# Attention heads normalised in transposed layout, by a partition shuffle of the denominator

## Chip, cores and metric

The kernel runs as one program on the 8 cores of one Trainium2 chip, two images of the batch of 16 on each core, without exchange between the cores. Its time is device microseconds of the slowest core; lower is better.

## What is computed

A convolutional recurrence over image rows and an orthogonal mixing layer come first (about 50 us of the kernel, not touched here). Then tokens (256 per image, 96 channels) pass twice through attention and a gated mixture of four experts:

```python
x = _L0_conv_ref(x, ...)                          # recurrence over 16 rows
x = x + _L1_conv_ref(_gn(x), L1_conv_Vv, L1_conv_Vh)
t = _to_tokens(x)
t = t + _L2_attn_ref(_ln_t(t), ...)               # 6 heads of 16, causal
t = t + _L2_ffn_ref(_ln_t(t), ...)                # 4 experts, 2 kept, HID = 384
t = t + _L3_attn_ref(_ln_t(t), ...)
t = t + _L3_ffn_ref(_ln_t(t), ...)
```

Each attention is softmax(q k^T) v per head, heads side by side, times an output matrix `wo` plus its bias.

## The kernel before

Engines run five programs written out by hand, tied by semaphores; nothing reorders them, so each engine does its work in the order of the code. `l` is the layer (0, 1), `b` the image of the core (0, 1), `h` the head, `g` a group of three heads, `t` or `k` a tile of 128 tokens. Each image owns four PSUM banks (`own_bank(b, 0..3)`).

Scores are kept transposed (keys on partitions), so `probs_T` needs no transposition. ScalarE takes the exponentials (`exp`), GpSimd clears the masked triangle (`causal`), and `weighted_values(l, b, g)` multiplies `vals` by `probs_T` on TensorE. `vals` has 32 columns per head: 16 values, a 1 at column D = 16, and zeros. The result has three heads of a group on 96 partitions, 32 each, and tokens along the columns: partitions 0 to 15 of a head hold its weighted values, partition 16 its denominator. Up to here nothing is divided. Then, per layer and image:

1. `copy_pv` (ScalarE, L446) copies 96x512 out of PSUM into `pv_sb`.
2. `transpose_pv` (TensorE, L756) turns it into four 128x96 blocks with tokens on partitions.
3. `normalise_heads` (VectorE, L1121) takes the reciprocal of the 12 denominators of a token row and multiplies; the result is `heads`.
4. `transpose_heads` (TensorE, L765) turns it back, two blocks.
5. `copy_heads` (ScalarE, L451) copies it into `heads_T`, whose row 96 is ones, for the bias.
6. `project_heads` (TensorE, L771) multiplies by `wo`, and `add_attention` (VectorE, L1132) adds to the tokens.

After `add_attention(l, 0)` come the layer norm of image 0, its transposition and its experts (`start_experts`, `expert_hidden`, `expert_out`, 12 rounds i of hidden, Gelu, out). For image 1 the steps 2, 4 and 6 stand between the rounds of image 0's experts, at i = 1, 2 and 4. `keep_warm` issues products whose result nobody reads. In layer 0 VectorE does some weight work (`low_part`, `round_b2`, `split_b2`, L980) ahead of `normalise_heads(0, 0)`. VectorE comes to `normalise_heads(l, 1)` after the first gate steps of image 0 (`differences`, L1155).

Of the kernel before, what the change touches and what calls it, by code (L numbers as in the profile page):

```python
# [6 lines left out]
F32 = mybir.dt.float32  # L7
# [64 lines left out]
def build(nc, x_d, lstm_d, const_d, vecs_d, att_d, ffn_d, out_d):  # L72
    ctx = ExitStack()
    with ctx:
# [18 lines left out]
        def part(blob, at, name, rows=slice(None)):  # L93
# [71 lines left out]
        pv_sb = sb("pv_sb", [TR, B, NG, T])  # L165
        wait_carrier = sb("wait_carrier", [128, B * NH])
        den = sb("den", [128, B, NG * TB, NT])
        heads = sb("heads", [128, B, TB, C])
        heads_T = sb("heads_T", [C + 1, B, T])
# [23 lines left out]
        att_loaded = [sem(f"att_loaded{l}") for l in range(LAYERS)]  # L193
        ffn_loaded = [sem(f"ffn_loaded{l}") for l in range(LAYERS)]
# [19 lines left out]
        st_mm, exp_done, causal_done, pv_mm, pv_copied, pvT_mm = (sems(n) for n in (  # L214
            "st_mm", "exp_done", "causal_done", "pv_mm", "pv_copied", "pvT_mm"))
        den_done, heads_done, headsT_mm, headsT_copied, proj_mm, att_added = (sems(n) for n in (
            "den_done", "heads_done", "headsT_mm", "headsT_copied", "proj_mm", "att_added"))
# [43 lines left out]
        def _(sp):  # L261
# [13 lines left out]
        def _(pool):  # L275
            nc.gpsimd.memset(zero_gf[0:G1, :, :], 0.0).then_inc(hid_zeroed, 1)
            pool.wait_ge(hid_zeroed, 1)
            for n, (ap, value) in enumerate(((table_out[:], 0.0), (half_neg[:], -0.5), (xh[C:ROWS, :].bitcast(F32), 1.0),
                              (xl[C:ROWS, :].bitcast(F32), 0.0), (ones_r[:].bitcast(F32), 1.0), (ones[:], 1.0),
                              (heads_T[C:C + 1, :, :], 1.0), (euler[:], float(np.e)), (shift[:], 0.0), (mask_t[:].bitcast(F32), 0.0), (mask_t[0:1, 1, 0:G1 - 1].bitcast(F32), 1.0),  # L280
                              (mask_t[G1:G1 + 1, 1, 0:G1 - 1].bitcast(F32), 1.0),
                              (mask_s[G1:, 1, G1 - 1:].bitcast(F32), MASKED), (vals[:, :, :, D + 1:VD], 0.0))):
# [4 lines left out]
            nc.gpsimd.memset(vals[:, :, :, D:D + 1], 1.0).then_inc(vals_set, 1)  # L287
# [56 lines left out]
        def _(act):  # L344
# [101 lines left out]
            def copy_pv(l, b):  # L446
                act.wait_ge(pv_mm[b], NG * (l + 1))
                nc.scalar.activation(pv_sb[:, b, :, :].rearrange("p g t -> p (g t)"), own_bank(b, PV)[0:TR, :], ACT.Copy
                                     ).then_inc(pv_copied[b], 1)

            def copy_heads(l, b):  # L451
                act.wait_ge(headsT_mm[b], l + 1)
                nc.scalar.activation(heads_T[0:C, b, :], own_bank(b, HEADS)[0:C, 0:T], ACT.Copy).then_inc(headsT_copied[b], 1)

# [12 lines left out]
            for l in range(LAYERS):  # L467
# [28 lines left out]
                for i in range(NI):  # L496
                    gelu(l, 0, i)
                    if i == 0:
                        copy_pv(l, 1)
                    if i == 3:  # L500
                        copy_heads(l, 1)
                    if i == 10:
                        round_tokens(2 * l + 1, 1)
# [17 lines left out]
        def _(pe):  # L521
# [222 lines left out]
            def weighted_values(l, b, g):  # L744

                pe.wait_ge(causal_done[b], NH * l + NT * (g + 1))
                if g == 0:
                    pe.wait_ge(exp_done[b], NH * l + 3)
# [7 lines left out]
            def transpose_pv(l, b):  # L756
                pe.wait_ge(pv_copied[b], l + 1)
                pe.wait_ge(exp_done[b], NH * l + 4)
                for g in range(NG):
                    for t in range(TB):  # L760
                        at = (TB * g + t) * TR
                        last = tr(own_bank(b, HEADS)[:, at:at + TR], pv_sb[:, b, g, t * HALF:(t + 1) * HALF], ident[0:TR, 0:TR])
                last.then_inc(pvT_mm[b], 1)

            def transpose_heads(l, b):  # L765
                pe.wait_ge(heads_done[b], l + 1)
                for t in range(TB):
# [69 lines left out]
            for l in range(LAYERS):  # L837
# [83 lines left out]
        def _(dve):  # L921
# [199 lines left out]
            def normalise_heads(l, b):  # L1121
                dve.wait_ge(pvT_mm[b], l + 1)
                pv = own_bank(b, HEADS)[:, 0:NG * TB * TR].rearrange("p (k j d) -> p k j d", k=NG * TB, j=NT)
# [281 lines left out]
```

## Time and profile before

| | |
|---|---|
| median of 3 runs | 174.5 us (172.23 to 175.27) |
| profiled execution | 171.97 us |
| its span, slowest core (5) | 170.3 us |
| spans of the 8 cores | 167.1 to 170.3 us |
| busy on core 5 | TensorE 145.9, VectorE 92.9, ScalarE 82.5, GpSimd 32.3 us |

The profile is one execution, read on the slowest core. PE is TensorE's matmuls, PEld its weight loads, DVE VectorE, ACT ScalarE, POOL GpSimd, SP SyncE. Times are microseconds from the start of the span.

### The profile page before, as it was taken

What the parts mean: (1) busy time and instruction counts of PE and PEld (TensorE: products, weight loads), DVE (VectorE), ACT (ScalarE), POOL (GpSimd) and SP (SyncE); (2) the same over time, 40 slices, a digit from 0 to 9 for tenths busy, and PEclk for the clock granted to TensorE, in tenths of its full rate; (3) what the DMA queues carried; (4) which work ended last, traced back from release to release, by engine and by line L of the source; (5) the groups of instructions that cost most, each with busy time, mean ns of one, the idle gap of its engine ahead of it and who ended that gap; (6) DMA issues with size and microseconds to landing.
All of it is one profiled execution on the core that took longest, in us unless ns stands there. A gap on an engine that the chain in (4) does not pass through costs nothing.

```text
span 170.3 us, 3598 instructions; the slowest of 8 cores (167.1 to 170.3 us)
## 1 busy us (share of the span) xinstructions
PE 145.9 (86%) x1365; PEld 119.6 (70%) x1365; DVE 92.9 (55%) x363; ACT 82.5 (48%) x222; POOL 32.3 (19%) x85
## 2 busy tenths in 40 slices
PE   6376867989994989887999999986989879999992
PEld 4366666866662977454699998975776547989991
DVE  2277778565657488924067578367145342842521
ACT  3135664554553645473434455652662734453541
POOL 7330000000013002535301060001240353013000
PEclk9999999999998799999569999995579999999999
DMA  4999800000000000000000000000000000000001
GB/s 123 251 306 327 305 7 2 4 0 4 0 0 2 4 0 0 2 4 0 0 0 4 0 0 2 4 0 2 0 0 4 0 0 0 4 0 0 0 4 46
DMA packets 1377, 6.00 MB, mean 35 GB/s; under 512 B 176, under 2 KB 400, under 8 KB 1104
## 3 DMA queue, kind: packets, MB, share of 16 engines
q1 hardware_dynamic: 1200, 5.54, 10.2%
q10 hardware_dynamic: 160, 0.23, 0.6%
q8 instruction: 11, 0.18, 0.4%
q14 instruction: 6, 0.05, 0.1%
HBM read 5.57 MB, written 0.20 MB: 34 GB/s over the span
## 4 chain that ended last, share of the span: by engine, by line
PE 63%; DVE 17%; ACT 6%; DMA 4%; issue 3%; POOL 3%; DVEq 0%; SPq 0%
PE psum L817 13%; DMA lstm_w<-in_lstm 4%; PE psum L798 4%; PE psum L560 4%; PE psum L802 3%; PE psum L799 3%; PE psum L752 3%; PE psum L667 3%; PE psum L588 3%; PE psum L813 2%; ACT probs_T L443 2%; PE psum L563 2%; PE psum L671 2%; PE psum L668 2%; DVE blk_max L1111 2%
## 5 line engine op out<-in xcount | busy, mean ns | idle before, releaser
L460 ACT ACTIVATE act_h<-psum,ffn_w 128x256 f32<-128x256 f32 x48 | 22.6, 473 | 23.2 <-PE psum L802 23.1
L817 PE MATMUL psum<-ffn_w,act_h 128*128 128x96 f32 x192 | 30.1, 284 | 0.0
L817 PEld LDWEIGHTS psum<-ffn_w,act_h 128*128 128x128 f32 x192 | 25.8, 196 | 1.8 <-issue 0.2
L798 PE MATMUL psum<-xh,w_high 128*128 128x256 f32 x48 | 17.8, 371 | 0.2
L560 PE MATMUL psum<-hid,lstm_w 112*48 112x32 f32 x120 | 10.4, 270 | 7.2 <-DVE hid L1040 6.1
L560 PEld LDWEIGHTS psum<-hid,lstm_w 112*48 112x48 f32 x120 | 8.5, 184 | 11.1 <-DVE hid L1038 9.3
L1104 DVE TENSOR_TENSOR qk_split<-psum,neg_high 112x512 fp32r<-112x512 f32 x12 | 8.2, 689 | 11.4 <-ACT neg_high L428 11.4
L802 PE MATMUL psum<-xl,w_high 128*128 128x256 f32 x48 | 14.0, 292 | 0.0
L799 PE MATMUL psum<-xh,w_low 128*128 128x256 f32 x48 | 13.7, 286 | 0.0
L428 ACT ACTIVATE neg_high<-psum,const 112x256 fp32r<-112x256 f32 x24 | 9.9, 471 | 7.1 <-PE psum L671 7.1
L308 POOL TENSOR_TENSOR ln_rstd<-ln_var,half_neg 128x2 f32<-128x2 f32 x8 | 6.0, 744 | 35.5 <-DVE ln_var L1088 35.3
L1111 DVE TENSOR_REDUCE blk_max<-psum 128x6 f32<-128x768 f32 x12 | 11.3, 953 | 2.5 <-PE psum L706 2.5
L544 PE MATMUL psum<-image,lstm_w 96*48 96x32 f32 x128 | 11.1, 268 | 1.7 <-DVE lstm_w L932 1.7
L1190 DVE SCALAR_TENSOR_TENSOR tok<-psum,gate,tok 128x96 f32<-128x96 f32 x28 | 7.6, 312 | 9.0 <-PE psum L817 8.8
L443 ACT ACTIVATE probs_T<-psum 128x384 f32<-128x384 f32 x24 | 10.2, 499 | 3.7 <-PE psum L741 3.7
L544 PEld LDWEIGHTS psum<-image,lstm_w 96*48 96x48 f32 x128 | 9.6, 194 | 2.5 <-DVE lstm_w L932 2.5
L546 PE MATMUL psum<-image,lstm_w 96*48 96x30 f32 x128 | 11.0, 266 | 0.0
L370 ACT ACTIVATE zero_gf<-psum 112x32 f32<-112x32 f32 x16 | 3.2, 198 | 15.5 <-PE psum L563 11.8
L798 PEld LDWEIGHTS psum<-xh,w_high 128*128 128x128 f32 x48 | 9.6, 199 | 1.6 <-issue 1.6
L314 POOL TENSOR_TENSOR wait_carrier<-half_neg 128x1 f32<-128x1 f32 x24 | 4.6, 192 | 30.8 <-ACT probs_T L443 30.8
L563 PE MATMUL psum<-hid,lstm_w 112*48 112x32 f32 x120 | 10.4, 268 | 0.0
L316 POOL TENSOR_SCALAR_AFFINE_SELECT probs_T<-probs_T 128x256 f32<-128x256 f32 x24 | 10.3, 429 | 0.0
(170 smaller groups left out, 344.5 us busy)
## 6 DMA issues: line engine op xcount, KB each, us to landing
ffn_w<-in_ffn SPq DMA_DIRECT2D x2, 1544.0 KB, 16.4
att_w<-in_att SPq DMA_DIRECT2D x2, 432.0 KB, 12.5
const<-in_const SPq DMA_DIRECT2D x1, 761.5 KB, 8.7
lstm_w<-in_lstm SPq DMA_DIRECT2D x1, 252.4 KB, 7.3
lstm_w<-in_lstm SPq DMA_DIRECT2D x1, 252.0 KB, 4.9
image<-in_x ACTq DMA_DIRECT2D x1, 192.0 KB, 5.2
out<-out_sb SPq DMA_DIRECT2D x2, 96.0 KB, 1.8
vecs<-in_vecs ACTq DMA_DIRECT2D x1, 34.0 KB, 7.1
```

What stands on the lines that cost most here:

```text
L316: nc.gpsimd.affine_select(out=blocks, in_=blocks, compare_op=ALU.is_ge, fill=0.0, base=0, pattern=[[0, 2], [1, HALF]], channel_multiplier= ...
L443: nc.scalar.activation(probs_T[:, b, h, :], own_bank(b, SCORES[h // 2][h % 2])[:, 0:3 * HALF], ACT.Exp, scale=QK_SCALE[l]).then_inc(exp_do ...
L460: nc.scalar.activation(act_h[:, b, i % 3, :], own_bank(b, HIDDEN[i % 2])[:, 0:T], ACT.Gelu, bias=part(ffn_w[l], FFN_AT, "b1")[:, i:i + 1]) ...
L544: mm(gate_out(r, q), wi[:, 1, q, :], x, start=True, stop=False, skip_group_check=True)
L546: last = mm(gate_out(r, q)[:, :, 1:W], wi[:, 0, q, :], x[:, :, 0:W - 1], start=False, stop=False, skip_group_check=True)
L560: mm(gate_out(r, q), ws[:, 1, q, :], hid[:, r, :, 2:W + 2], start=False, stop=False, skip_group_check=True)
L563: last = mm(gate_out(r, q), ws[:, 0, q, :], hid[:, r, :, 0:W], start=False, stop=True, skip_group_check=True)
L798: mm(out, w1_high[l][:, w], xh[:, cols], start=True, stop=False)
L799: mm(out, w1_low[l][:, w], xh[:, cols], start=False, stop=False)
L802: mm(out, w1_high[l][:, w], xl[:, cols], start=False, stop=True).then_inc(h_mm[b], 1)
L817: last = mm(out[:, t, :], act_h[:, b, i % 3, t * HALF:(t + 1) * HALF], part(ffn_w[l], FFN_AT, "w2")[:, i * C:(i + 1) * C], start=False, st ...
L1111: nc.vector.tensor_reduce(blk_max[:, b, 2 * j:2 * j + 2, :], pair, AX.X, ALU.max).then_inc(s_max[b], 1)
```

## The change

The weighted values stay transposed. VectorE reads them from PSUM: a shuffle copies partition 16 of each block of 32 to all 32 partitions of it (`den`, 96x256 per group), a reciprocal of all of `den`, and a product give `heads`, still transposed, heads on partitions. The output matrix is laid out to fit: `wo_rows` has 96 rows for each group, each head's 16 rows at its 32-row block, zeros between, and the bias on partition 16 of the first head of group 0, where the normalised denominator is 1. It is zeroed by two memsets of GpSimd and brought by eight more DMAs of SyncE. The projection is two products per token tile, summed over the groups. The two groups of weighted values lie in two banks (2 and 3), the projection in bank 0. For image 1 the projection stands at i = 2 in place of i = 4. The copies and transpositions of steps 1, 2, 4 and 5 are gone.

```diff
-        V = PV = 2
+        V = 2
+        PV = (2, 3)
...
+            sp.wait_ge(setup, SETUP_N)
+            for l in range(LAYERS):
+                wo = part(att_d[l], ATT_AT, "wo", slice(0, C + 1))
+                by_head = wo[0:C, :].rearrange("(g j d) c -> j d g c", g=NG, j=NT)
+                for j in range(NT):
+                    sp.dma_start(wo_rows[l][VD * j:VD * j + D, :, :], by_head[j]).then_inc(wo_loaded[l], 16)
+                sp.dma_start(wo_rows[l][D:D + 1, 0, :], wo[C:C + 1, :]).then_inc(wo_loaded[l], 16)
...
-            nc.gpsimd.memset(vals[:, :, :, D:D + 1], 1.0).then_inc(vals_set, 1)
+            nc.gpsimd.memset(vals[:, :, :, D:VD], 1.0).then_inc(vals_set, 1)
...
-                copy_pv(l, 0)
                 copy_shift(l, 1)
                 for h in range(NH):
                     exp(l, 1, h)
-                    if h == 3:
-                        copy_heads(l, 0)
...
-                        last = mm(own_bank(b, PV)[VD * j:VD * (j + 1), g * T + k * HALF:(g + 1) * T], vals[:, TB * b + k, h, :],
+                        last = mm(own_bank(b, PV[g])[VD * j:VD * (j + 1), k * HALF:T], vals[:, TB * b + k, h, :],
...
+            def project_heads(l, b):
+                pe.wait_ge(wo_loaded[l], 16 * (NT + 1))
+                pe.wait_ge(exp_done[b], NH * l + 5)
+                out = own_bank(b, HEADS)
                 for g in range(NG):
+                    pe.wait_ge(heads_done[b], NG * l + g + 1)
                     for t in range(TB):
+                        last = mm(out[:, t * C:(t + 1) * C], heads[:, b, g, t * HALF:(t + 1) * HALF], wo_rows[l][:, g, :],
+                                  start=g == 0 and t == 0, stop=g == NG - 1, skip_group_check=True)
                 last.then_inc(proj_mm[b], 1)
...
                 for i in range(NI):
-                    if i == 1:
-                        transpose_pv(l, 1)
                     if i == 2:
-                        transpose_heads(l, 1)
-                    if i == 4:
                         project_heads(l, 1)
...
             def normalise_heads(l, b):
                 for g in range(NG):
+                    e, total = 2 * (NG * l + g), den[:, b, g, :]
+                    pv = own_bank(b, PV[g])[0:TR, 0:T]
+                    dve.wait_ge(pv_mm[b], NG * l + g + 1)
+                    nc.vector.stream_shuffle(total, pv, [D] * 32).then_inc(den_step[b], 1)
+                    dve.wait_ge(den_step[b], e + 1)
+                    nc.vector.reciprocal(total, total).then_inc(den_step[b], 1)
+                    dve.wait_ge(den_step[b], e + 2)
+                    tt(heads[:, b, g, :], pv, total, ALU.mult).then_inc(heads_done[b], 1)
```

VectorE in layer 0, from the last of the b2 work to the first layer norm instruction of image 0; before, then now:

```order
L980 SCALAR_TENSOR_TENSOR b_split<-b_high,const,ffn_w 2x384 [waits b2_rounded] x2
L1124 RECIPROCAL den<-psum 128x12 [waits pvT_mm0]
L1128 TENSOR_TENSOR heads<-psum,den 128x2x48 [waits den_done0]
L1128 TENSOR_TENSOR heads<-psum,den 128x2x48
L1135 TENSOR_TENSOR tok<-tok,psum 128x192 [waits proj_mm0]
L1081 BN_STATS ln_st<-tok 128x6 [waits att_added0]
```

```order
L953 SCALAR_TENSOR_TENSOR b_split<-b_high,const,ffn_w 2x384 [waits b2_rounded] x2
L1099 STREAM_SHUFFLE den<-psum 96x256 [waits pv_mm0]
L1101 RECIPROCAL den<-den 96x256 [waits den_step0]
L1103 TENSOR_TENSOR heads<-psum,den 96x256 [waits den_step0]
L1099 STREAM_SHUFFLE den<-psum 96x256 [waits pv_mm0]
L1101 RECIPROCAL den<-den 96x256 [waits den_step0]
L1103 TENSOR_TENSOR heads<-psum,den 96x256 [waits den_step0]
L1108 TENSOR_TENSOR tok<-tok,psum 128x192 [waits proj_mm0]
L1054 BN_STATS ln_st<-tok 128x6 [waits att_added0]
```

Three instructions that wait for TensorE's second transposition became six that wait for the weighted values alone, two by two groups.

TensorE in layer 0, from image 1's second pair of shifted scores to image 1's weighted values, with image 0's heads between them; before, then now:

```order
L741 MATMUL psum<-shift_T,neg_sel 128x384 x2
L768 MATMUL psum<-const,heads 96x128 [waits heads_done0]
L768 MATMUL psum<-const,heads 96x128
L733 MATMUL psum<-qk_split 128x256 [waits exp_done1,s_max1]
L733 MATMUL psum<-qk_split 128x256
L735 MATMUL psum<-qk_split 128x128 x2
L741 MATMUL psum<-shift_T,neg_sel 128x384 x2
L774 MATMUL psum<-att_w,heads_T 128x96 [waits headsT_copied0]
L774 MATMUL psum<-att_w,heads_T 128x96
L752 MATMUL psum<-probs_T,vals 32x256 [waits exp_done1,causal_done1]
```

```order
L732 MATMUL psum<-shift_T,neg_sel 128x384 x2
L724 MATMUL psum<-qk_split 128x256 [waits exp_done1,s_max1]
L724 MATMUL psum<-qk_split 128x256
L726 MATMUL psum<-qk_split 128x128 x2
L732 MATMUL psum<-shift_T,neg_sel 128x384 x2
L753 MATMUL psum<-wo_rows,heads 128x96 [waits heads_done0,exp_done0,wo_loaded0]
L753 MATMUL psum<-wo_rows,heads 128x96
L753 MATMUL psum<-wo_rows,heads 128x96 [waits heads_done0]
L753 MATMUL psum<-wo_rows,heads 128x96
L742 MATMUL psum<-probs_T,vals 32x256 [waits exp_done1,causal_done1]
```

The transpositions of `heads` (L768) are gone from between the scores, and the projection (L753) has four products, the second pair with a wait of its own for VectorE.

TensorE in layer 1, rounds i = 1 and i = 2 of image 0's experts with image 1's heads among them; before, then now:

```order
L762 MATMUL psum<-const,pv_sb 128x96 [waits exp_done1,pv_copied1]
L762 MATMUL psum<-const,pv_sb 128x96 x3
L798 MATMUL psum<-xh,w_high 128x256 [waits gelu_done0]
L799 MATMUL psum<-xh,w_low 128x256
L802 MATMUL psum<-xl,w_high 128x256
L817 MATMUL psum<-ffn_w,act_h 128x96 [waits gelu_done0]
L817 MATMUL psum<-ffn_w,act_h 128x96
L768 MATMUL psum<-const,heads 96x128 [waits heads_done1]
L768 MATMUL psum<-const,heads 96x128
L798 MATMUL psum<-xh,w_high 128x256 [waits gelu_done0]
```

```order
L777 MATMUL psum<-xh,w_high 128x256 [waits gelu_done0]
L778 MATMUL psum<-xh,w_low 128x256
L781 MATMUL psum<-xl,w_high 128x256
L796 MATMUL psum<-ffn_w,act_h 128x96 [waits gelu_done0]
L796 MATMUL psum<-ffn_w,act_h 128x96
L753 MATMUL psum<-wo_rows,heads 128x96 [waits heads_done1,exp_done1,wo_loaded1]
L753 MATMUL psum<-wo_rows,heads 128x96
L753 MATMUL psum<-wo_rows,heads 128x96 [waits heads_done1]
L753 MATMUL psum<-wo_rows,heads 128x96
L777 MATMUL psum<-xh,w_high 128x256 [waits gelu_done0]
```

The projection stands where the second transpositions were, so that the wait for VectorE comes there and everything left of the experts is queued behind it.

## Rows read from the trace of the kernel before

**Rows 1.** The page, part 1: busy us (share of the span) x instructions of each engine.

```profile
PE 145.9 (86%) x1365; PEld 119.6 (70%) x1365; DVE 92.9 (55%) x363; ACT 82.5 (48%) x222; POOL 32.3 (19%) x85
```

**Rows 2.** The chain that ended last: start us, us, what.

```profile
71.46 0.60 ACT pv_sb L448
...
75.24 0.70 PE psum L774 x4
75.97 0.36 DVE tok L1135
...
135.51 0.37 DVE tok L1135
```

**Rows 3.** Span and mean granted TensorE clock of two cores.

```profile
core 0: 167.2 us, clock 0.969
...
core 5: 170.3 us, clock 0.940
```

**Rows 4.** Instructions of tiles pv_sb and heads_T: duration ns min/median/max.

```profile
L448 ACT ACTIVATE pv_sb<-psum x4: 592/592/593, 71.5 to 142.0; 96x512 f32<-96x512 f32 x4
...
L774 PE MATMUL psum<-att_w,heads_T x16: 275/275/351, 75.2 to 147.3; 97*128 97x96 f32 x16
```

**Rows 5.** Timeline, layer 1, image 1, gate, transpositions and projection.

```profile
139.40 0.19 PEld L798 LDWEIGHTS psum<-xh,w_high 128*128 128x128 f32 x1 [0.50 <-issue]
...
140.98 0.17 DVE L1155 TENSOR_TENSOR g_diff<-psum,g_max 128x8 f32<-128x8 f32 x1
...
143.16 0.42 PEld L762 LDWEIGHTS psum<-const,pv_sb 96*128 96x128 f32 x4
...
143.52 0.19 PEld L798 LDWEIGHTS psum<-xh,w_high 128*128 128x128 f32 x1
...
144.61 0.42 PE L768 MATMUL psum<-const,heads 128*96 128x128 f32 x2
...
144.79 0.36 PE L798 MATMUL psum<-xh,w_high 128*128 128x256 f32 x1
...
146.84 0.53 PEld L774 LDWEIGHTS psum<-att_w,heads_T 97*128 97x128 f32 x4
...
147.29 0.19 PEld L798 LDWEIGHTS psum<-xh,w_high 128*128 128x128 f32 x1
```

**Rows 6.** VectorE's groups by form: busy us, mean ns | idle before.

```profile
L1099 DVE TENSOR_TENSOR xl<-psum,xh 96x256 fp32r<-96x256 f32 x8 | 3.3, 418 | 3.4 <-ACT xh L419 3.3
...
L1124 DVE RECIPROCAL den<-psum 128x12 f32<-128x12 f32 x4 | 0.9, 233 | 9.6 <-PE psum L762 9.6
...
L1160 DVE RECIPROCAL g_sum<-g_sum 128x2 f32<-128x2 f32 x4 | 0.7, 166 | 0.1
...
L992 DVE RECIPROCAL refl_coef<-refl_coef 32x16 f32<-32x16 f32 x1 | 0.2, 241 | 0.0
```

**Rows 7.** Timeline, layer 0, image 0: start, us, engine, line, operation [idle before].

```profile
71.14 1.13 DVE L980 SCALAR_TENSOR_TENSOR b_split<-b_high,const,ffn_w 2x384 fp32r<-2x384 f32 x2
...
74.56 0.42 PE L741 MATMUL psum<-shift_T,neg_sel 64*128 64x384 f32 x2
```

**Rows 8.** Timeline, layer 1, image 0, VectorE.

```profile
130.48 0.16 DVE L1119 TENSOR_TENSOR shift<-blk_max 128x6 f32<-128x6 f32 x1
```

**Rows 9.** Timeline, layer 0, image 1, and two windows, the 7th number PEclk.

```profile
79.87 0.19 PEld L798 LDWEIGHTS psum<-xh,w_high 128*128 128x128 f32 x1 [0.50 <-issue]
...
81.45 0.17 DVE L1155 TENSOR_TENSOR g_diff<-psum,g_max 128x8 f32<-128x8 f32 x1
...
87.62 0.63 PE L768 MATMUL psum<-const,heads 128*96 128x128 f32 x2
...
90.12 0.53 PEld L774 LDWEIGHTS psum<-att_w,heads_T 97*128 97x128 f32 x4
...
82.00:86.00 4.00, 4.00 (x24) 2.85 (x19) 0.00 (x0) 1.39 (x3) 1.34 (x1) 0.50 0.00 0
138.00:142.00 4.00, 3.46 (x29) 2.45 (x29) 1.15 (x5) 0.85 (x2) 1.94 (x6) 1.00 0.00 0
```

More of the change, by code:

```diff
@@ L164, in build @@
         probs_T = sb("probs_T", [128, B, NH, 3 * HALF])
-        pv_sb = sb("pv_sb", [TR, B, NG, T])
         wait_carrier = sb("wait_carrier", [128, B * NH])
-        den = sb("den", [128, B, NG * TB, NT])
-        heads = sb("heads", [128, B, TB, C])
-        heads_T = sb("heads_T", [C + 1, B, T])
+        den = sb("den", [TR, B, NG, T])
+        heads = sb("heads", [TR, B, NG, T])
+        wo_rows = [sb(f"wo_rows{l}", [TR, NG, C]) for l in range(LAYERS)]
         table_out = sb("table_out", [1, 2 * LAYERS + 1])
@@ L193, in build @@
         att_loaded = [sem(f"att_loaded{l}") for l in range(LAYERS)]
+        wo_loaded = [sem(f"wo_loaded{l}") for l in range(LAYERS)]
         ffn_loaded = [sem(f"ffn_loaded{l}") for l in range(LAYERS)]
@@ L213, in build @@
             "s_mm", "s_max", "shift_done", "shiftT_mm", "shiftT_copied"))
[L214 to L217, printed above, removed]
+        st_mm, exp_done, causal_done, pv_mm = (sems(n) for n in ("st_mm", "exp_done", "causal_done", "pv_mm"))
+        den_step, heads_done, proj_mm, att_added = (sems(n) for n in ("den_step", "heads_done", "proj_mm", "att_added"))
         gate_mm, gate_step, gate_exp, gate_done = (sems(n) for n in ("gate_mm", "gate_step", "gate_exp", "gate_done"))
@@ L250, in own_bank @@
         def own_bank(b, k): return bank[NBANKS * b + k]
-        TOK = GATE = 0
-        V = PV = 2
+        TOK = GATE = HEADS = 0
+        V = 2
+        PV = (2, 3)
         QK = (1, 2, 3)
         SCORES = ((0, 1), (2, 3), (0, 1))
-        SHIFT = HEADS = 3
+        SHIFT = 3
         HIDDEN = (1, 2)
@@ L444, in exp @@
                                      scale=QK_SCALE[l]).then_inc(exp_done[b], 1)
[L446 to L453, printed above, removed]
             def gelu(l, b, i):
@@ L497, in _ @@
                     gelu(l, 0, i)
[L498 to L501, printed above, removed]
                     if i == 10:
@@ L746, in weighted_values @@
                 pe.wait_ge(causal_done[b], NH * l + NT * (g + 1))
-                if g == 0:
-                    pe.wait_ge(exp_done[b], NH * l + 3)
+                pe.wait_ge(exp_done[b], NH * l + 3 + g)
                 for k in range(TB):
@@ L1121, in normalise_heads @@
             def normalise_heads(l, b):
-                dve.wait_ge(pvT_mm[b], l + 1)
-                pv = own_bank(b, HEADS)[:, 0:NG * TB * TR].rearrange("p (k j d) -> p k j d", k=NG * TB, j=NT)
-                nc.vector.reciprocal(den[:, b, :, :], pv[:, :, :, D]).then_inc(den_done[b], 1)
-                dve.wait_ge(den_done[b], l + 1)
                 for g in range(NG):
-                    cols = slice(g * NT * D, (g + 1) * NT * D)
-                    last = tt(heads[:, b, :, cols].rearrange("p t (j d) -> p t j d", j=NT), pv[:, TB * g:TB * (g + 1), :, 0:D],
-                              den[:, b, TB * g:TB * (g + 1), :].unsqueeze(3).to_broadcast([128, TB, NT, D]), ALU.mult)
-                last.then_inc(heads_done[b], 1)
+                    e, total = 2 * (NG * l + g), den[:, b, g, :]
[6 more added lines that the diff above has]
+                    tt(heads[:, b, g, :], pv, total, ALU.mult).then_inc(heads_done[b], 1)
             def add_attention(l, b):
```

22 lines of the change are left out of this document (2 added, 20 removed).

## The prediction

> **What bounds the kernel now.** I read the page's busy shares first: TensorE is busy 86% of the span, VectorE 55%, ScalarE 48% [rows 1]. That is an average, so the question is who is waited for where the heads are made. The chain that ended last, in order of time, shows two kinds of place. For image 0 of each layer it is a serial relay: copy of the weighted values on ScalarE, (transposition, division, transposition, copy of the heads), projection on TensorE, addition on VectorE [rows 2]. For image 1 the same steps stand between the expert matmuls of image 0, where the chain is TensorE alone. So a time saved or lost ahead of `add_attention(l, 0)` moves everything behind it, and in the expert phase any wait of TensorE is lost whole. The kernel's time is that of the slowest core, core 5 here [rows 3]: 170.3 us of span, 171.97 us for the execution, 1.67 us around it.
>
> **What goes.** Per layer and image: a ScalarE copy of 592 ns [rows 4], a second one of the heads, and six transposition passes. What these take of TensorE is read from where the next work starts: in the expert phase of layer 1 the four of the weighted values 143.16 to 143.52, 0.36 us, the two of the heads 144.61 to 144.79, 0.18 us [rows 5]. The projection becomes two products per token tile with 96 rows each in place of one with 97. An fp32 product is two passes in the trace (x16 for 8 products [rows 4]), so the projection goes from 4 to 8 passes, which take 0.45 us in the expert phase (146.84 to 147.29 [rows 5]) and so 0.9 after, and 0.70 us ahead of it [rows 2], so with 0.14 for each further one 1.26 after. **TensorE gains 0.54 and pays 0.45 us per expert phase: nothing.** ScalarE's share is 48% and TensorE's 86% [rows 1], and in the expert phase the chain holds TensorE alone, so the copies are worth nothing there. Ahead of the exponentials of image 1 it counts a little: the scores no longer follow four transpositions, so I let the exponentials start 0.4 us earlier in layer 1 and 0.3 in layer 0, which is less than those 0.36 to 0.5 us and the copy together.
>
> **What comes, on VectorE.** Per layer and image, before: one reciprocal of 12 columns (233 ns [rows 6]) and two products of 96 columns. After: twice a shuffle of 96x256 out of PSUM, a reciprocal of 96x256 and a product of 96x256, each waiting for the one before.
> - Product and shuffle: the nearest row is the 96x256 subtraction out of PSUM, 418 ns [rows 6]. No row shows a shuffle; between the small instruction's 0.17 and twice this row's, 0.84, I take 0.42 us. It may need a second small instruction that loads the permutation; a small VectorE instruction is 0.17 us [rows 6], so a pair of shuffles costs 0 to 0.34 us more. I take 0.
> - Reciprocal: three rows [rows 6]. 2 columns 166 ns, 12 columns (PSUM) 233, 16 columns 241. Other work does not grow like this: 256 columns subtracted take 418 ns, 1.0 ns per column above the 166. From 2 to 12 columns it is 6.7 ns per column, from 2 to 16 5.4, from 12 to 16 2.0 (two forms). At 256 columns: 166 + 254 x 5.4 = 1.53 us, 166 + 254 x 6.7 = 1.87 us, 241 + 240 x 2.0 = 0.72 us; the lower bound is an ordinary pass, 0.42 us. I take **R = 1.7 us**, between the first two, since only they explain why 12 columns already cost 67 ns more than 2.
>
> Weighed against the skill: the row shows 5.4 to 6.7 ns for a column. The Trainium skill, "VectorE: DVE Perf Modes", section "First, the fixed hardware budget", says that Reciprocal runs on iterative-divide operations with a repeat count of 8. Read as eight cycles of its 0.96 GHz per column, an estimate by that page is 2.13 us + 0.15 = 2.28 us, 0.58 above mine; the trace's slope lies below that and far above one cycle, so it agrees in direction.
>
> One group is 0.42 + R + 0.42 and three gaps of 0.03 us: 2.63 us. Two groups: 5.26 us.
>
> **The four places** (times of the profiled execution, what lies before each taken as unmoved):
> 1. Layer 0, image 0. VectorE's order puts the b2 work first; it ends at 72.27 [rows 7]. Heads are ready at 72.30 + 5.26 = 77.56. TensorE would be free for them at 74.65 (the last scores end 74.98 [rows 7], 0.33 earlier). From the last wait on, 0.04 + 0.73 (75.24 to 75.97 [rows 2], four passes as in the second group) gives add_attention at 78.33 instead of 75.97: **+2.36**. With R = 0.42 the heads would be ready at 75.0 and TensorE's eight passes decide, 76.0: 0.
> 2. Layer 1, image 0. VectorE is free at 130.64 [rows 8]; 135.93 + 0.77 = 136.70 instead of 135.51 [rows 2]: **+1.19**.
> 3. Layer 1, image 1. normalise_heads(1, 1) follows the gate differences, which end 141.15 [rows 5]; heads ready at 146.44. TensorE comes to project_heads at i = 2 at about 144.05 (143.16 and the round i = 1, 143.52 to 144.61 less 0.2 of waiting), two rounds sooner than before. It waits; the hidden products behind it start at 146.44 + 0.04 + 0.45 = 146.93. Before, they started at 144.79 with 0.45 still to pay, 145.24: **+1.69**.
> 4. Layer 0, image 1. On core 5 this stretch ran at a granted clock of 0.50 [rows 9], 1.2 GHz. TensorE came to i = 2 at 87.62 [rows 9] and would come 0.55 earlier without the first transpositions, 87.07; the heads are ready at 81.65 + 5.26 = 86.91: **0**. A core at full clock there pays 1.7, but core 0 starts 3.1 us shorter [rows 3]: 167.2 + 6.9 = 174.1, below core 5's 175.5.
> Sum on the slowest core: 2.36 + 1.19 + 1.69 = 5.24, so 171.97 + 5.24 = **177.2 us**.
>
> **The clock.** TensorE idles 2 to 3 us longer ahead of each expert phase. Core 5 was at 0.50 from 82 to 86 us in layer 0, at the same point of layer 1 at 1.00 [rows 9]. The same work, first hidden product to image 1's projection, took 10.25 us there (79.87 to 90.12 [rows 9]) and 7.44 in layer 1 (139.40 to 146.84 [rows 5]): 2.8 us. If layer 1 falls too, that costs 2.8 less the 1.69 of waiting which it hides, 1.1 us: 178.3.
>
> **Hidden.** Eight more DMA issues stand on SyncE's queue behind the weights; SyncE now waits for the setup memsets there, and only the output transfers at the end are queued behind. They bring 74 KB behind the weights and are needed 50 us later. GpSimd loses three memsets and gets three, and waits for the vecs transfer behind them. Its causal masks may slow beside VectorE's long passes, but TensorE now comes to them later than before. add_expert(l, 0, 0) must be done before i = 6: VectorE reaches it by 149.6 in place 3, TensorE needs it at 150.3. Slack 0.7 us; it goes if R passes 2.0.
>
> **The runs.** The profiled execution (171.97) is 2.5 us below the median of 174.5 and beside the lowest, 172.23. On the median the sum would be 179.7 to 180.8. The spread is about one low-clock stretch, and the changed kernel has little left to lose to it, so I take a point between: **179.0 us**, +2.6%. A measurement of this kernel tells about 2%, 3.5 us, from no change.
>
> **Rivals.**
> - *A cheap reciprocal (0.42 to 0.72 us): not slower.* It decides by one number: place 1 breaks even at R = 0.52, place 2 at 1.1, place 3 at 0.9. At 0.42 the terms are 0, -0.06 and -0.27: 171.6 on the profiled execution, 174 on the median; at 0.72, 172.1 and 174.6. For it: only the step from 12 to 16 columns. Chance 0.13, time 171.5 to 175.
> - *Eight cycles per column.* If a fixed part of 0.15 us hides the first two columns, the 83 ns above it are 8.3 ns for each of 10, and R = 0.15 + 256 x 8.3 ns = 2.28. All three waiting places grow by 2 x 0.58: +3.5, 180.7 on the profiled execution and up to 182.5 on my point; place 3 then also waits for the expert sums. Against it: 16 columns would then be 266 ns or more, and are 241. Chance 0.12.
> - *Faster by a better clock.* The reciprocal is cheap, fewer little transpositions leave TensorE on dense work, and layer 0 of the slowest core keeps 2.4 GHz: 171.6 - 2.8 = 168.8. Against it: idle time rises in every case. Chance 0.03.
> - *The change does less than it says*, the permutation load or the shuffle being slow (a microsecond each): +2 per place on top, 183 to 185. Chance 0.06.
> - *The forecast*, R of 1.53 to 1.87 us (-1.0 to +1.0 over three places) around 177.2 and 178.3 on the profiled execution, up to 2.5 more on the median: 176 to 181.5. Chance 0.66.
>
> The range 173.5 to 182.5 leaves out most of the cheap case and the slow shuffle, about 0.18. Faster by over 2%: 0.04. Within 2% (the cheap case, and the low end of the forecast's): 0.24. Slower: 0.72.
>
> **What would show it.** The RECIPROCAL of 96x256 at 1.5 to 1.9 us (below 0.9 refutes the step that carries the sum); the shuffle near 0.42; TensorE's projection waiting for VectorE's heads 2 to 3 us in places 1 and 3; the exponentials of image 1 0.3 to 0.4 us earlier; a granted clock of 0.50 after the heads in both layers on more cores. The prediction is wrong if the reciprocal is cheap, or if the waits appear and the slowest core's span grows by under 3 us.

## The result, and the profile after

The changed kernel takes 186.18 us in the median of 4 runs (184.03 to 187.90), the kernel before, on the same chip, 174.34 (172.23 to 175.27): a ratio of 1.070 with a 95% interval of 1.046 to 1.094. It is **slower by 7%, 11.8 us**. The forecast was slower, at 179.0; the time lies above the range, whose end was 182.5. The profiled execution took 186.28 us. Ratios and intervals in this document leave out slow executions, in which one die is over 1% behind the other at a lower clock or the whole is over 1.5% above the kernel's fastest, here that of 187.90 us.

The page of the changed kernel, parts 1 and 2. It answers to [rows 1]; the last line here is the clock of the kernel before:

```profile
PE 155.6 (84%) x1357; PEld 128.6 (70%) x1357; DVE 110.7 (60%) x383; ACT 79.7 (43%) x214; POOL 32.2 (17%) x85
...
PEclk9999999999987999569955999975699699559999
```

```profile
PEclk9999999999998799999569999995579999999999
```

TensorE has 8 instructions fewer and is busy 9.7 us longer. Work that got no larger took longer, and the lines of the clock say why: each digit is a fortieth of the span, and there are more slices at 5 and 6, about half the clock, than before.

The groups of the new steps, of all in the trace (out<-in xcount | busy us, mean ns of one | idle us before them, and what ended it):

```profile
L1101 DVE RECIPROCAL den<-den 96x256 f32<-96x256 f32 x8 | 14.0, 1749 | 0.3
...
L753 PE MATMUL psum<-wo_rows,heads 96*128 96x96 f32 x32 | 6.5, 336 | 6.6 <-DVE heads L1103 6.6
...
L1099 DVE STREAM_SHUFFLE den<-psum 96x256 f32<-96x256 f32 x8 | 3.5, 440 | 0.0
L1103 DVE TENSOR_TENSOR heads<-psum,den 96x256 f32<-96x256 f32 x8 | 3.4, 420 | 0.3
```

The reciprocal takes 1.749 us (1.7 in the prediction), the shuffle 0.440 and the product 0.420 (0.42 each). TensorE waited 6.6 us for the heads in all.

The slowest core, its span and mean granted clock:

```profile
core 2: 184.6 us, clock 0.878
```

All eight cores lie between 179.5 and 184.6 us, the middle of them at 180.7 (168.7 before). Core 0, 167.2 before [rows 3], is at 180.5. So it is no matter of one unlucky core. Core 2 is the slowest, and the rows below are its own. I call the median of the eight spans of a profiled execution the median core; it moves less from chip to chip than the slowest.

**Where the time went.** Four instructions of VectorE cut each layer into pieces that hold the same work in both kernels: the addition of each image's attention, and the maximum of each image's gate. In the kernel before (its slowest core, 5), between the two additions already shown, and in layer 1, image 1:

```profile
81.25 0.17 DVE L1154 TENSOR_REDUCE g_max<-psum 128x2 f32<-128x8 f32 x1 [1.04 <-PE psum L786]
90.85 0.35 DVE L1135 TENSOR_TENSOR tok<-tok,psum 128x192 f32<-128x192 f32 x1 [0.67 <-PE psum L774]
98.22 0.17 DVE L1154 TENSOR_REDUCE g_max<-psum 128x2 f32<-128x8 f32 x1 [1.26 <-PE psum L786]
...
147.57 0.35 DVE L1135 TENSOR_TENSOR tok<-tok,psum 128x192 f32<-128x192 f32 x1
154.90 0.17 DVE L1154 TENSOR_REDUCE g_max<-psum 128x2 f32<-128x8 f32 x1 [1.81 <-PE psum L786]
```

The same in the changed kernel:

```profile
78.60 0.35 DVE L1108 TENSOR_TENSOR tok<-tok,psum 128x192 f32<-128x192 f32 x1 [1.26 <-PE psum L753]
83.89 0.17 DVE L1127 TENSOR_REDUCE g_max<-psum 128x2 f32<-128x8 f32 x1 [1.04 <-PE psum L765]
92.56 0.34 DVE L1108 TENSOR_TENSOR tok<-tok,psum 128x192 f32<-128x192 f32 x1
104.44 0.17 DVE L1127 TENSOR_REDUCE g_max<-psum 128x2 f32<-128x8 f32 x1 [1.61 <-PE psum L765]
143.42 0.35 DVE L1108 TENSOR_TENSOR tok<-tok,psum 128x192 f32<-128x192 f32 x1 [1.01 <-PE psum L753]
148.72 0.17 DVE L1127 TENSOR_REDUCE g_max<-psum 128x2 f32<-128x8 f32 x1 [1.04 <-PE psum L765]
157.39 0.34 DVE L1108 TENSOR_TENSOR tok<-tok,psum 128x192 f32<-128x192 f32 x1
169.26 0.17 DVE L1127 TENSOR_REDUCE g_max<-psum 128x2 f32<-128x8 f32 x1 [1.98 <-PE psum L765]
```

Differences of these starts, and of the two of [rows 2] (135.51 among them), piece by piece:

| piece | before, core 5 | after, core 2 | difference |
|---|---|---|---|
| up to the addition, layer 0, image 0 | 75.97 | 78.60 | +2.63 |
| gate maximum to the addition of image 1, layer 0 | 9.60 | 8.67 | -0.93 |
| **that addition to the next gate maximum, layer 0** | 7.37 | 11.88 | **+4.51** |
| up to the addition, layer 1, image 0 | 37.29 | 38.98 | +1.69 |
| gate maximum to the addition of image 1, layer 1 | 6.79 | 8.67 | +1.88 |
| **that addition to the next gate maximum, layer 1** | 7.33 | 11.87 | **+4.54** |

That is 14.3 us, the whole growth of the span from 170.3 to 184.6. The second row is negative because core 5 had run it at half clock before [rows 9]. The two bold rows, 9 of the 14 us, hold no instruction that the change touches. They are those of core 2. In layer 0 the first bold row is 7.25 us on core 0, about 8.8 on four cores, 10.3 on two and 11.88 on core 2; in layer 1 it is 8.8 to 11.9. Before, it was 7.3 to 7.4 on every core.

TensorE around image 1's heads in layer 0 of the changed kernel (start us, us, ..., [idle before <-releaser]):

```profile
87.18 0.61 PE L753 MATMUL psum<-wo_rows,heads 96*128 96x96 f32 x4
...
89.65 0.69 PE L753 MATMUL psum<-wo_rows,heads 96*128 96x96 f32 x4 [1.86 <-DVE heads L1103]
90.11 0.37 PE L777 MATMUL psum<-xh,w_high 128*128 128x256 f32 x1
...
90.92 0.37 PE L777 MATMUL psum<-xh,w_high 128*128 128x256 f32 x1
...
92.68 0.56 PE L777 MATMUL psum<-xh,w_high 128*128 128x256 f32 x1
...
94.17 0.56 PE L777 MATMUL psum<-xh,w_high 128*128 128x256 f32 x1
```

TensorE waits 1.86 us for the second half of the heads. Then a round of the experts takes 0.81 us (90.11 to 90.92). Two rounds later it takes 1.49 (92.68 to 94.17). The same core's windows (stretch, its length, then PE, PEld, DVE, ACT and POOL busy, then the granted clock):

```profile
86.00:90.00 4.00, 2.14 (x18) 1.98 (x19) 3.83 (x9) 0.63 (x2) 0.00 (x0) 1.00 0.00 0
90.00:94.00 4.00, 4.00 (x24) 3.70 (x24) 3.40 (x19) 1.25 (x3) 0.07 (x1) 0.70 0.00 0
94.00:98.00 4.00, 4.00 (x19) 3.60 (x18) 1.94 (x6) 1.12 (x3) 0.62 (x1) 0.50 0.00 0
98.00:102.00 4.00, 4.00 (x20) 3.90 (x19) 0.72 (x4) 1.29 (x3) 0.00 (x0) 0.52 0.02 4
...
158.00:162.00 4.00, 4.00 (x19) 3.60 (x17) 1.62 (x9) 1.42 (x3) 0.69 (x1) 0.50 0.00 0
```

While TensorE waits, it is busy 2.14 of 4 us and the clock is at 1.00, 2.4 GHz. The clock falls to 0.50, 1.2 GHz, **after** the wait, when TensorE is busy without a gap, and stays there for some 10 us. The same comes in layer 1. All eight cores wait 1.84 to 1.86 us here in each layer, and 15 of the 16 waits are followed by a low stretch; core 0 kept 2.4 GHz in layer 0. The Trainium skill, "TensorE: Matmul & The Clock Gate", part 1, says that a gate passes only part of the clock's pulses by how busy the array has recently been; the order of these rows, first the idle time and then the low clock, agrees.

### The profile page after: what moved, and what is told of

Read it like the earlier page. It is cut to its first block, busy times and chain, and to the rows that moved or that the text cites. A ratio compares the mean times of both kernels' runs of the same rounds, so it can differ in the third digit from the quotient of the medians.

```text
span 184.6 us, 3606 instructions; the slowest of 8 cores (179.5 to 184.6 us)
## 1 busy us (share of the span) xinstructions
PE 155.6 (84%) x1357; PEld 128.6 (70%) x1357; DVE 110.7 (60%) x383; ACT 79.7 (43%) x214; POOL 32.2 (17%) x85
## 4 chain that ended last, share of the span: by engine, by line
PE 58%; DVE 26%; DMA 8%; issue 3%; ACT 2%; SPq 1%; POOL 0%; DVEq 0%
PE psum L796 13%; DMA ffn_w<-in_ffn 8%; DVE den L1101 8%; PE psum L777 4%; DVE blk_max L1084 4%; PE psum L781 3%; PE psum L518 3%; PE psum L778 3%; PE psum L551 2%; PE psum L658 2%; PE psum L579 2%; PE psum L792 2%; PE psum L742 2%; PE psum L659 2%; PE psum L662 2%
## 5 line engine op out<-in xcount | busy, mean ns | idle before, releaser
L796 PE MATMUL psum<-ffn_w,act_h 128*128 128x96 f32 x192 | 34.5, 314 | 0.0
L796 PEld LDWEIGHTS psum<-ffn_w,act_h 128*128 128x128 f32 x192 | 30.1, 225 | 2.0 <-issue 0.7
L777 PE MATMUL psum<-xh,w_high 128*128 128x256 f32 x48 | 19.6, 409 | 0.2
L551 PE MATMUL psum<-hid,lstm_w 112*48 112x32 f32 x120 | 10.4, 270 | 8.0 <-DVE hid L1013 7.8
L551 PEld LDWEIGHTS psum<-hid,lstm_w 112*48 112x48 f32 x120 | 8.5, 184 | 11.8 <-DVE hid L1011 10.1
L1077 DVE TENSOR_TENSOR qk_split<-psum,neg_high 112x512 fp32r<-112x512 f32 x12 | 8.2, 688 | 11.4 <-ACT neg_high L435 11.4
L778 PE MATMUL psum<-xh,w_low 128*128 128x256 f32 x48 | 15.0, 313 | 0.0
L1101 DVE RECIPROCAL den<-den 96x256 f32<-96x256 f32 x8 | 14.0, 1749 | 0.3
L753 PE MATMUL psum<-wo_rows,heads 96*128 96x96 f32 x32 | 6.5, 336 | 6.6 <-DVE heads L1103 6.6
L518 PE MATMUL psum<-idle 128*128 128x512 f32 x21 | 10.2, 615 | 1.5 <-DVE idle L898 1.5
L778 PEld LDWEIGHTS psum<-xh,w_low 128*128 128x128 f32 x48 | 10.9, 227 | 0.0
L330 POOL TENSOR_TENSOR g_exp<-euler,g_diff 128x8 f32<-128x8 f32 x4 | 6.5, 1638 | 24.7 <-DVE g_diff L1128 24.7
```

What stands on the lines that cost most here:

```text
L518: mm(bank[at][:, 0:n], idle[:, 0:HALF], idle[:, 0:n], start=True, stop=True)
L551: mm(gate_out(r, q), ws[:, 1, q, :], hid[:, r, :, 2:W + 2], start=False, stop=False, skip_group_check=True)
L777: mm(out, w1_high[l][:, w], xh[:, cols], start=True, stop=False)
L778: mm(out, w1_low[l][:, w], xh[:, cols], start=False, stop=False)
L796: last = mm(out[:, t, :], act_h[:, b, i % 3, t * HALF:(t + 1) * HALF], part(ffn_w[l], FFN_AT, "w2")[:, i * C:(i + 1) * C], start=False, st ...
L1101: nc.vector.reciprocal(total, total).then_inc(den_step[b], 1)
```

## The experiments

My theory, A in the expectations: TensorE's waits for the heads cost 2 to 3 us in image 0, and in the expert phase each costs its own length and, on top, a stretch at 1.2 GHz behind it. The rivals, in words: the new projection or its layout is itself slow (B); VectorE as a whole has become the bound (C); a wait costs its length, and the low clock has another cause and comes anyway (D). By none of these would a low stretch come and go with the wait. The first four runs shared a chip, on which the kernel before took 172.66 us. The changed kernel ran on another, so I give the loss against the kernel before on the same chip too: the ratio of the changed kernel is 1.070.

**1. A short operation in place of the reciprocal.** Changed kernel, with the division left out:

```diff
-nc.vector.reciprocal(total, total).then_inc(den_step[b], 1)
+tt(total, total, total, ALU.mult).then_inc(den_step[b], 1)
```

> The changed kernel with the 96x256 reciprocal replaced by an ordinary product of the same tile (its output leaves the division out). Theory A (the reciprocal's 1.75 us make TensorE wait at both images' projections, and each wait brings a stretch at 1.2 GHz behind it): all of it goes, 171 to 175 us, ratio to before 0.98 to 1.00, one to two low-clock stretches a core as before. Rival B (it is the layout: eight passes in the projection, three VectorE steps per group, the projection two rounds earlier): most stays, 182 us or more.

Measured: 175.54 us (175.12 to 176.74), ratio 1.022 (1.013 to 1.030). That is 10.6 us less than the changed kernel, or two thirds of its loss by the ratios (1.022 for 1.070), for the length of one instruction alone; by the median core (167.8 us for 180.7) the whole loss goes. A slow projection or layout would have kept it. The time is a little above what A expected, and the cores show where that comes from:

```profile
core 6: 173.5 us, clock 0.780
core 7: 166.0 us, clock 0.959
```

Seven cores end at 166.0 to 168.2 us, one at 173.5. That one had a stretch at half clock in layer 1 which core 7 hadn't. Core 6, 138 to 146 us:

```profile
138.00:142.00 4.00, 4.00 (x23) 2.52 (x23) 3.11 (x12) 1.16 (x3) 1.64 (x1) 0.53 0.00 0
142.00:146.00 4.00, 4.00 (x20) 4.00 (x20) 1.86 (x12) 0.47 (x1) 0.00 (x0) 0.50 0.00 0
```

The time of the program is that of its unluckiest core.

**2. Take the wait away, keep the reciprocal.** Changed kernel, with image 1's projection two rounds later, where the order before had it:

```diff
-                    if i == 2:
+                    if i == 4:
                         project_heads(l, 1)
```

> The changed kernel with image 1's projection back at round i = 4 of the experts; the reciprocal stays. Theory A: two rounds of 0.8 us cover the wait of 1.9 us there almost wholly, so the waits and the 4.5 us lost behind each of them go in both layers: 186.2 - 2 x (1.9 + 4.5) = 173 to 176 us; the waits at image 0 (2.6 and 1.7 us) stay. Rival C (VectorE comes late to the expert sums, 3.5 us of work more ahead of them, and TensorE waits for those): under 2 us come back, 184 us or more. Rival D (the waits cost their own length and the low clock comes anyway): about 4 us come back, 182.

Measured: 176.86 us (176.40 to 177.88), ratio 1.029 (1.023 to 1.036). The same instructions, 9.3 us less (7 by the ratios), though 0.9 above what A expected. VectorE's work and the projection's passes are those of the changed kernel, so B and C, which put the loss down to either, fall; D expected about 182. TensorE on core 2, where it comes to the projection; and the windows behind it, in layer 0 and layer 1:

```profile
89.67 1.07 PE L753 MATMUL psum<-wo_rows,heads 96*128 96x96 f32 x8
90.52 0.36 PE L777 MATMUL psum<-xh,w_high 128*128 128x256 f32 x1
```

```profile
94.00:98.00 4.00, 3.99 (x31) 3.46 (x30) 3.61 (x13) 1.78 (x4) 0.70 (x1) 1.00 0.02 4
98.00:102.00 4.00, 4.00 (x32) 3.70 (x32) 2.20 (x11) 1.82 (x4) 2.03 (x2) 1.00 0.00 0
...
158.00:162.00 4.00, 4.00 (x34) 3.77 (x33) 2.05 (x11) 1.98 (x5) 1.64 (x1) 1.00 0.00 0
```

All eight passes stand in a row without a wait, and the clock stays at 1.00, on all eight cores from 86 to 106 us and from 150 to 166. The two waits were 1.9 us each.

**3. Keep the wait, fill it.** Changed kernel, with eight products of 512 columns that nobody reads ahead of image 1's second wait:

```diff
                 for g in range(NG):
+                    if b == 1 and g == 1:
+                        keep_warm(NBANKS + 1, 8)
                     pe.wait_ge(heads_done[b], NG * l + g + 1)
```

> The changed kernel with eight products of 512 columns, whose result nobody reads, between the two groups of image 1's projection, where TensorE waits 1.9 us for VectorE. The wait stays as long (it is filled, possibly 0.2 us longer). Theory A: the clock stays at 2.4 GHz behind it, so the 4.5 us per layer come back: 186.2 - 9 = 176 to 179 us. Rival D (low clock has another cause than this idle time) or C: no change, 185 to 187 us.

Measured: 179.23 us (178.61 to 179.49), ratio 1.042 (1.036 to 1.047): 7.0 us less than the changed kernel, 5 by the ratios and by the median core (175.5 for 180.7). A expected 176 to 179, D 185 to 187. Core 6, its slowest:

```profile
89.02 0.61 PE L755 MATMUL psum<-wo_rows,heads 96*128 96x96 f32 x4
89.41 2.09 PE L518 MATMUL psum<-idle 128*128 128x512 f32 x8
91.48 0.69 PE L755 MATMUL psum<-wo_rows,heads 96*128 96x96 f32 x4
91.95 0.36 PE L779 MATMUL psum<-xh,w_high 128*128 128x256 f32 x1
...
92.75 0.37 PE L779 MATMUL psum<-xh,w_high 128*128 128x256 f32 x1
```

From the first half of the projection to the second are 2.46 us (2.47 in the changed kernel). The heads are as late as before, the expert work is delayed as long as before, and the round behind still takes 0.80 us. Only the low stretch is gone: the clock behind the waits is 1.00 on all eight cores, and the bold rows of the table are 7.24 to 7.26 us on each. **This run tells the two costs apart: the stretches at 1.2 GHz behind the two waits are worth 5 to 7 us of the kernel's time (9.2 on core 2 alone), and run 2, which has neither stretch nor wait, is 2.4 us below this one on the same chip.** That the bare waits come to 2.4 and not to their 3.7 stays open. D falls here too: the low clock does not come anyway.

**4. The wait alone, in the kernel before.** One reciprocal of an unused 96x256 tile ahead of image 1's division, nothing else of the change (the tile is filled once by a memset of GpSimd, which TensorE and VectorE wait for at the start):

```diff
                 dve.wait_ge(pvT_mm[b], l + 1)
+                if b == 1:
+                    nc.vector.reciprocal(extra[:], extra_in[:])
```

> The kernel before with one reciprocal of 96x256, of a tile nobody uses, ahead of the heads of image 1 in each layer. It makes TensorE wait about 1.5 us at round i = 2 and changes nothing else. Theory A: 2 x (1.5 + up to 4.5), less where the stretch was low already: +6 to +12 us, 180 to 186. Rival D (a wait costs its length): +3 us, 177. Rival B: nothing, 174.

Measured: 185.51 us (183.96 to 186.04) against 172.66; there is no ratio with an interval for it, so I go by the lowest of the four. One delay of 1.75 us per layer, on an engine busy 55% of the time, costs 11 us or more. TensorE on core 7 waits for it here, and this is what follows on core 7 and on core 0, which waited just as long (1.65 us, at 87.44):

```profile
89.13 0.66 PE L772 MATMUL psum<-const,heads 128*96 128x128 f32 x2 [1.65 <-DVE heads L1136]
```

```profile
90.00:94.00 4.00, 4.00 (x19) 3.60 (x18) 1.85 (x10) 1.16 (x3) 0.00 (x0) 0.50 0.00 0
```

```profile
90.00:94.00 4.00, 4.00 (x34) 3.77 (x33) 3.51 (x14) 1.74 (x4) 0.69 (x1) 1.00 0.02 4
```

Core 0 kept 2.4 GHz and ended at 170.8 us, core 7 fell to 1.2 GHz and ended at 182.2. Core 7 had been low from 82 to 86 us as well and was back at 1.00 when the wait began; core 3, at 1.00 up to its wait, fell 2 us behind it. So such a wait does not always bring the low clock: three cores kept 2.4 GHz and ended at 170.8 to 171.6 us, 2 to 3 above the kernel before, and five fell and ended at 175.2 to 182.2. In 8 cores some core gets it, and that one counts. What decides which core falls, no run shows.

**5 and 6. The other gaps of the kernel before.** If a gap costs a stretch at 1.2 GHz behind it, then filling the gaps that the kernel always had should gain. The turn between the layers stood at 0.50 already, here on core 5:

```profile
116.00:120.00 4.00, 3.65 (x17) 2.87 (x17) 2.35 (x7) 1.20 (x3) 0.21 (x1) 0.50 0.00 0
```

Eight idle products at the turn (5); these, and 8 in place of 4 ahead of the experts (6):

```diff
                     scores(l + 1, 0, 2)
+                    keep_warm(NBANKS + 1, 8)
                     project_v(l + 1, 0)
```

```diff
                 weighted_values(l, 1, 0)
-                keep_warm(HIDDEN[1], 4)
+                keep_warm(HIDDEN[1], 8)
```

> The kernel before with eight products of 512 columns, whose result nobody reads, at the turn from layer 0 to layer 1, where TensorE idles 1.9 us for VectorE's maxima and all eight cores fall to 1.2 GHz behind it. Theory A (idle time of TensorE is what calls the low clock): the stretch from 114 to 126 us stays at 2.4 GHz on every core; its two expert-free windows of 4 us at 0.50 and two at 0.7 give back 2 to 3 us: 170 us, ratio 0.98. Rival D (the low clock there has another cause, or the work there is bound by VectorE and ScalarE): ratio 0.995 to 1.01.

> As the run before, and eight instead of four such products ahead of the experts of each layer, where TensorE idles 1.1 us for the layer norm. Theory A: also the low stretch at 80 to 88 us, which four of eight cores show before, goes: another 0 to 2 us on the slowest core, 168 to 170 us. Rival: the added products delay the transposition of the tokens by up to 0.3 us per layer and gain nothing, 170.5.

The kernel before took 173.95 us there. Measured: with the first edit 169.69 us (five of six executions 167.09 to 170.35, the sixth, the profiled one, 280.3), ratio 0.974 (0.963 to 0.986); with both **167.16 us** (166.14 to 168.51), ratio **0.969 (0.961 to 0.977)**. This is faster than either kernel. The windows of run 6's slowest core, 1, ahead of the experts and at the turn:

```profile
76.00:80.00 4.00, 3.83 (x26) 2.31 (x25) 1.98 (x8) 2.06 (x4) 2.29 (x7) 1.00 0.02 4
116.00:120.00 4.00, 3.79 (x31) 3.04 (x30) 0.69 (x1) 3.39 (x9) 1.78 (x8) 1.00 0.00 0
```

From image 1's gate maximum in layer 0 to image 0's addition in layer 1 all eight cores take 34.3 us, in the kernel before 37.2 to 37.3: the turn gave back 3 us on each. They end at 162.8 to 164.8 us, nearer together than before (167.1 to 170.3).

**7 and 8. The change with its gaps filled.** The changed kernel with the projection at round 4, the two fillers of run 6, and idle products between the two groups of image 0's projection (7); the short operation of run 1 with run 6's fillers, the division left out (8):

```diff
                 for g in range(NG):
+                    if b == 0 and g == 1:
+                        keep_warm(NBANKS * b + 2, 6 if l == 0 else 3)
                     pe.wait_ge(heads_done[b], NG * l + g + 1)
```

> The changed kernel with its projection of image 1 back at round 4, and fillers at all three places: six (layer 0) and three (layer 1) between the two groups of image 0's projection, eight ahead of the experts, eight at the turn. Theory A: the reciprocals cost their bare waits alone, 2.6 + 1.7 us and about 0.5 each at round 4, on a kernel without low clock: the run before it (169) + 4 to 5 = 173 to 175. Rival D: 176 to 177, as with round 4 alone.

> The changed kernel with the reciprocal replaced by an ordinary product (the division left out), its projection at round 2, and the fillers ahead of the experts and at the turn. It is the bound for this layout with a cheap division. Theory A: no wait and no low clock, 167 to 169 us, within 1 us of the kernel before with the same fillers. Rival B (the layout itself costs): 172 or more.

Measured, beside the same 173.95: (7) 175.48 us (173.38 to 176.13), ratio 1.012 (1.000 to 1.025); (8) 170.24 us (169.64 to 170.54), ratio 0.986 (0.978 to 0.994). Run 7 lies a little above A's 173 to 175 and below D's 176. It is not better than the kernel before and 8.3 us behind run 6, the fair comparison, as both have their gaps filled. Run 8 missed what was expected of it, 167 to 169. So even with a reciprocal as short as a product the layout of the change is 3.1 us behind the kernel before with the same fillers.

**9. Is that the projection's place?** Run 8 with the projection at round 4:

> The changed kernel with the reciprocal replaced by a product (division left out), the fillers ahead of the experts and at the turn, and image 1's projection at round 4 in place of 2. It asks why the layout with a cheap division (170.2) stays 3 us behind the kernel before with the same fillers (167.2). If it is the projection at round 2, which waits for VectorE's group 1 and calls low clock behind it: 167 to 168 us. If it is something of the layout in front of the experts or at the turn: 169.5 to 171, with the low stretches at 76 and 130 us still there.

Measured: 170.69 us (170.61 to 171.01) beside 172.09, ratio 0.994 (0.992 to 0.996). No gain, so it isn't. Image 0's projection on core 1, ahead of layer 0's experts:

```profile
74.58 1.93 PE L753 MATMUL psum<-wo_rows,heads 96*128 96x96 f32 x8
```

As many passes take 1.07 us in run 2 at full clock (image 1's). The low clock has come earlier here: five of eight cores are at 0.56 to 0.85 from 74 to 82 us. In run 6 all eight are at 1.00 there. A reading that fits is that the transpositions and copies which the change removes kept TensorE at work in just this place; no run here isolates that.

**10. Which image carries the loss?** The changed kernel with the long reciprocal for image 0 alone, and the product for image 1 (its division left out):

```diff
-nc.vector.reciprocal(total, total).then_inc(den_step[b], 1)
+if b == 0:
+    nc.vector.reciprocal(total, total).then_inc(den_step[b], 1)
+else:
+    tt(total, total, total, ALU.mult).then_inc(den_step[b], 1)
```

> The changed kernel with the long reciprocal for image 0 alone; image 1's is replaced by a product (its division left out). No fillers. It splits the loss of 11.8 us: Theory A says that image 0's waits (2.6 and 1.7 us) come on top of the run without any long reciprocal (175.5), so 178 to 180 us, and that image 1's waits with the low clock behind them are the larger part, 6 to 8 us. Rival: image 0 carries most, 183 us or more.

Measured: 173.97 us (173.80 to 174.96) beside 172.09, ratio 1.014 (1.010 to 1.018). I had expected 178 to 180, by adding image 0's waits to run 1's 175.5. That sum was wrong, as run 1's time is set by one core with its stretch at half clock in layer 1's experts; here all eight are at 1.00 from 142 to 154 us and end at 169.7 to 172.3. So the two medians don't tell what image 0's reciprocals cost. The starts do. Image 0's addition in layer 0 on core 0, in run 1 and in run 10:

```profile
75.62 0.35 DVE L1108 TENSOR_TENSOR tok<-tok,psum 128x192 f32<-128x192 f32 x1 [0.89 <-PE psum L753]
```

```profile
78.63 0.36 DVE L1111 TENSOR_TENSOR tok<-tok,psum 128x192 f32<-128x192 f32 x1 [1.26 <-PE psum L753]
```

Over the eight cores it starts at 75.1 to 77.0 us in run 1 and at 77.1 to 79.4 in run 10; from image 1's gate maximum to image 0's addition in layer 1 it is 36.9 to 37.4 us and 38.7 to 39.1. Image 1's pieces are alike but on run 1's slow core. So image 0's reciprocals cost some 4 us of a core's time (median core 171.5 us for 167.8), as places 1 and 2 of the prediction have it, and image 1's, with the low clock behind them, the other 9 (180.7 for 171.5).

## Why the prediction was right and wrong

- **What comes on VectorE: right.** R was put at 1.7 us and is 1.749; with 166 ns at 2 columns that is (1749 - 166) / 254 = 6.2 ns per column, between the two slopes of 5.4 and 6.7 that were chosen over 2.0. A group takes 0.44 + 1.75 + 0.42 and gaps, 2.67 us (2.63). The instruction that loads the permutation takes 9 ns; its bounds had been 0 and 170.
- **The rivals on R: refuted.** The cheap reciprocal and eight cycles per column (2.28 us) both miss 1.749, and the shuffle at 0.440 us refutes the slow shuffle. An estimate by the "repeat count of 8" of the Trainium skill, "VectorE: DVE Perf Modes", section "First, the fixed hardware budget", was 0.53 us too long: the measurement decides.
- **Place 1: right.** From the end of the b2 work to the addition it was 72.27 to 75.97, 3.70 us [rows 2, 7]. Now:

```profile
70.99 1.14 DVE L953 SCALAR_TENSOR_TENSOR b_split<-b_high,const,ffn_w 2x384 fp32r<-2x384 f32 x2
...
72.79 2.56 ACT L450 ACTIVATE probs_T<-psum 128x384 f32<-128x384 f32 x6 [0.53 <-PE psum L732]
...
77.39 1.17 PE L753 MATMUL psum<-wo_rows,heads 96*128 96x96 f32 x4 [1.38 <-DVE heads L1103]
```

  72.13 to 78.60 is 6.47 us, +2.77 (forecast +2.36). 0.4 of it is the projection: its last four passes took 1.17 us instead of 0.70, the low clock again.
- **Places 2 and 3: right.** +1.35 (forecast 1.19), from VectorE's last work ahead of the heads to the addition: 130.64 to 135.51 before [rows 2, 8], 137.20 to 143.42 after (the table's +1.69 has another 0.34 from ahead of that work). And +1.88 (forecast 1.69), the fifth row of the table. The exponentials of layer 0 came 0.35 us earlier against the end of the b2 work, as put. That the DMA issues and the memsets stayed hidden fits these sums; no run isolates it.
- **Place 4: wrong.** It was put at 0, because core 5 had come to it late, at 1.2 GHz [rows 9]. In the changed kernel no core does: from image 0's gate maximum to the addition all eight take 8.65 to 8.67 us, and the wait is whole, 1.86 us (the clock of core 2 from 82 to 86 us is 1.00, that of the others 0.74 to 1.00). The stretch at half clock had been counted as cover for a wait. Cover of that kind goes when the work ahead of it moves. On core 5 the lost cover is paid back by the stretch's own 2.8 us (the table's -0.93), so this step alone was not the error.
- **The clock: wrong, and this is the error.** It allowed 1.1 us, for one low stretch in one layer that came *ahead of* image 1's heads and hid part of the wait there. What came on the slowest core are two, *behind* image 1's heads, 4.5 us each, 9.0 in all, hidden by nothing. The step asked whether TensorE's longer idle time ahead of the expert phase would pull the clock down there. That stretch came as well, only earlier: from 78 to 82 us all eight cores are at 0.50 to 0.75. It was nearly free, for image 0's addition to its gate maximum takes 5.29 us on core 2 (5.28 before) and at most 0.9 more elsewhere. The step did not ask the same of the new wait inside the phase, which it had itself worked out at 1.7 us. Its signs have a clock of 0.50 "after the heads in both layers", but its sum prices no such stretch behind a wait. A row of the kernel before hinted at it: core 5 fell to 0.50 at 82 us [rows 9], in the midst of full work, 3 us behind this wait:

```profile
78.92 0.42 PE L656 MATMUL psum<-const,ln_x 128*96 128x128 f32 x2 [1.09 <-DVE ln_x L1093]
```

  Runs 2 and 3 show that the stretches hang on the wait, and run 4 brings them about without the rest of the change.

The sum by measured terms, from 170.3 us of span: 2.6 + 1.7 + 1.9 for places 1 to 3, -0.9 for place 4 with core 5's stretch gone, 9.0 for the clock: 184.6.

## What to carry to other kernels

A wait in the middle of dense TensorE work can cost, beside its own length, more than twice that again behind it (1.86 and up to 4.6 us here). So price it with the stretch that follows, or move the consumer until it doesn't wait, or fill it with products nobody reads. And before a slow elementwise instruction takes the place of copies and transpositions, ask who waits for it: here those that went had stood beside other work, and 256 columns of reciprocal, in place of 12, stood ahead of it.

## What the hardware showed

- The reciprocal of VectorE takes 1.749 us for 96x256, where a product or shuffle of that size takes 0.42 to 0.44: its price goes by columns, 6.2 ns each, taken from 2 to 256 (by that line 12 columns take 228 ns and 16 take 253; measured 233 and 241).
- Idle gaps of 1.65 to 1.9 us in TensorE's expert work were followed, at once or within 3 us of their end, by some 3 to 10 us at 1.2 GHz, in 15 of 16 cases in the changed kernel. The same gap on three of eight cores in run 4 was not. With the gap filled (run 3) none was. I had not expected the fall behind the gap, in the midst of full work.
- With the gaps filled (run 6) all eight cores end within 2.0 us of each other; in the kernel before within 3.2, in run 4 within 11.4, and the slowest is the program's time.
- A core with a low mean clock need not be a slow one: run 6's core 7 has 0.860, as it stood at 0.50 from 10 to 40 us, in the recurrence, and it ends first, at 162.8 us.
